# Attention contexts and one- or two-column products issued as four column tiles of 32, in a two-block convolutional kernel on 8 cores

**Profile.** How to read it: one execution, slowest core, us unless ns; L and a number is a source line. 1 busy time by engine, 2 the same in 40 slices (tenths; PEclk the granted TensorE clock), 3 DMA queues, 4 the chain that set the end, 5 groups by cost and what they waited for, 6 DMA issues and landing times.

```text
span 204.1 us, 2872 instructions; the slowest of 8 cores (186.9 to 204.1 us)
## 1 busy us (share of the span) xinstructions
PE 190.2 (93%) x890; PEld 153.9 (75%) x890; DVE 147.0 (72%) x282; ACT 130.2 (64%) x238; POOL 58.3 (29%) x79
## 2 busy tenths in 40 slices
PE   0599999999999999999999999999999999989981
PEld 0589898746985668887888888888889768968670
DVE  0569265431779436998989799899978999885293
ACT  2025210015704467989989796999899978996580
POOL 7398003000114001493232233133133310150250
PEclk9998888678886888888888888888888888899998
DMA  6993000000000000058999889889979992500127
GB/s 146 266 311 107 0 5 0 0 0 3 0 0 2 0 0 5 0 112 154 174 185 192 161 168 193 157 157 181 186 149 193 185 189 54 103 3 0 51 109 251
DMA packets 6350, 21.18 MB, mean 104 GB/s; under 512 B 832, under 2 KB 832, under 8 KB 6208
## 3 DMA queue, kind: packets, MB, share of 16 engines
q0 software_dynamic: 4032, 14.68, 38.1%
q1 hardware_dynamic: 2304, 6.33, 10.1%
HBM read 4.23 MB, written 2.10 MB: 31 GB/s over the span
## 4 chain that ended last, share of the span: by engine, by line
PE 89%; DMA 3%; issue 2%; DVE 2%; ACT 1%; DVEq 1%; SPq 0%; ACTq 0%
PE bank L1616 16%; PE bank L1424 15%; PE bank L1630 14%; PE bank L1595 10%; PE bank L1700 7%; PE bank L1514 6%; PE bank L1691 4%; PE bank L1682 4%; DMA x<-in_x 3%; PE bank L1542 2%; PE bank L1552 2%; PE bank L1533 1%; DVE x L845 1%; PE bank L1574 1%; PE bank L1440 1%
## 5 line engine op out<-in xcount | busy, mean ns | idle before, releaser
L755 DVE SCALAR_TENSOR_TENSOR plane_q<-pad_q,params,plane_q 128x1024 f32<-128x1024 f32 x25 | 30.9, 1276 | 1.1 <-ACT plane_q L1183 1.1
L386 POOL TENSOR_TENSOR ln_rstd<-ln_var,minus_half 128x2 f32<-128x2 f32 x16 | 16.4, 1031 | 32.9 <-DVE ln_var L700 16.6
L1616 PE MATMUL bank<-plane_h_f32r,convT_hi 128*128 128x512 f32 x48 | 21.7, 451 | 0.0
L1616 PE MATMUL bank<-plane_l_f32r,convT_hi 128*128 128x512 f32 x48 | 20.8, 433 | 0.0
L1616 PE MATMUL bank<-plane_h_f32r,convT_lo 128*128 128x512 f32 x48 | 20.8, 433 | 0.0
L1595 PE MATMUL bank<-x,wmid 128*128 128x512 f32 x32 | 20.4, 798 | 0.0
L755 DVE SCALAR_TENSOR_TENSOR plane_g<-pad_k,params,plane_g 128x1024 f32<-128x1024 f32 x15 | 19.2, 1278 | 0.1
L411 POOL DMA_DIRECT2D plane_g<-tap_product x13 | 11.2, 864 | 24.4 <-ACT tap_product L1201 18.6
L1111 ACT ACTIVATE plane_g<-bank,gn_columns 128x512 f32<-128x512 f32 x8 | 5.5, 683 | 19.8 <-DVE gn_columns L640 17.5
L1630 PE MATMUL bank<-pad_hi_v,diag_hi_v 128*128 128x512 f32 x36 | 16.3, 452 | 0.2 <-DVE pad_lo_v L762 0.2
L1700 PE MATMUL bank<-woutT,plane_t 128*128 128x256 f32 x64 | 16.4, 406 | 0.0
(11 more groups left out here) (165 smaller groups left out, 461.6 us busy)
## 6 DMA issues: line engine op xcount, KB each, us to landing
plane_g<-tap_product POOLq DMA_DIRECT2D x13, 512.0 KB, 5.0
plane_t<-tap_product POOLq DMA_DIRECT2D x8, 512.0 KB, 5.0
plane_q<-tap_product POOLq DMA_DIRECT2D x7, 512.0 KB, 4.9
x<-in_x SPq DMA_DIRECT2D x4, 512.0 KB, 8.6
result<-x SPq DMA_DIRECT2D x8, 256.0 KB, 3.0
wmid<-in_w_mid SPq DMA_DIRECT2D x1, 1028.0 KB, 9.9
conv_raw<-in_w_conv SPq DMA_DIRECT2D x1, 768.0 KB, 13.4
woutT<-in_w_outT SPq DMA_DIRECT2D x1, 256.0 KB, 13.2
```

Source lines behind the costliest of these rows:

```text
L386: nc.gpsimd.tensor_tensor(ln[i][n]["rstd"][:, blocks], ln[i][n]["var"][:, blocks], minus_half[:, blocks], ALU.pow).then_inc(done[n][f"ln_r ...
L755: nc.vector.scalar_tensor_tensor(acc, seen, taps[:, COLUMN[name], tap:tap + 1], acc, ALU.mult, ALU.add).then_inc(done[n]["tap_" + name], 1)
L1616: last = mm(bank[:], w[:, k, col:col + P], half(v, k, h), start=i == 0, stop=i == len(parts) - 1)
```

**Timings so far.**

| what | value |
|---|---|
| time, median of 3 | 206.25 us (206.02 to 206.89) |
| profiled execution: its own time / span of its slowest core | 205.81 us / 204.1 us |
| span of the 8 cores | 186.9 to 204.1 us |
| PE busy | 190.2 us, 93% |
| PEld busy (weight loads) | 153.9 us, 75% |
| DVE busy | 147.0 us, 72% |
| ACT busy | 130.2 us, 64% |
| POOL busy | 58.3 us, 29% |

**Task.**

```python
def _L0_conv_ref(input_, ...):            # block 0, with n = images, c = 256, m = 1024 pixels
    f_v, f_k, f_q = (_conv1x1(input_, W, b) for W, b in ((W_v, b_v), (W_k, b_k), (W_q, b_q)))
    A = jnp.einsum('ncm,ndm->ncd', f_v, f_k)
    f_r = jnp.einsum('ncd,ndl->ncl', A, f_q) / HW
    return _conv1x1(f_r, W_r, b_r)

def _L1_conv_ref(fmap, ...):              # block 1, 8 heads of 32 channels
    x = chan_ln(fmap, g_norm)
    q = dwconv3(conv1x1(x, wq1), wq_dw)
    k = dwconv3(conv1x1(x, wk1), wk_dw)
    v = dwconv3(conv1x1(x, wv1), wv_dw)
    q, k, v = map(to_bhnc, (q, k, v))     # one 1024 x 32 matrix for each head
    q = jax.nn.softmax(q, axis=-1) * SCALE
    k = jax.nn.softmax(k, axis=-2)
    context = jnp.einsum('bnd,bne->bde', k, v)      # 32 x 32 for each head
    out = jnp.einsum('bnd,bde->bne', q, context)
    out = jax.nn.silu(out)
    out = conv1x1(out, w_out)
    return chan_ln(out, g_out)

x = x + _L0_conv_ref(_gn(x), ...)         # _gn: group norm, 32 groups of 8 channels
x = x + _L1_conv_ref(_gn(x), ...)
```

**Patch.** A new helper `column` issues one product with one or two streamed columns as four matmuls: each takes 32 columns of the weights and writes the 32 partitions of the bank that belong to them. The six stages named above use it. `context` issues, for each pixel block, four matmuls, one for each head: 32 weight columns of k against that head's 32 columns of v, into the 32 partitions of that head and columns 0 to 31 of the bank, where before there was one of 128 against 128. `context_out` reads the 32 columns four times over (a broadcast) and still writes 128x128 through the mask. Beside this the order of the calls on TensorE, VectorE, ScalarE, GpSimd and in the stores is another one, and the bank tables with it; apart from `ORDER`, `FILLS`, `TAP_BUFFER` and `STORES`, whose contents are permuted, the work in the calls is as it was.

```diff
@@ context_out (VectorE)
-                nc.vector.scalar_tensor_tensor(ctx_sb[n][:, c, :], bank[:, 0:P], krec[n][:, c:c + 1], head_mask[:],
-                                               ALU.mult, ALU.mult).then_inc(emptied[b], 1)
+                by_head = lambda ap: ap.rearrange("p (j e) -> p j e", e=DH)
+                nc.vector.scalar_tensor_tensor(by_head(ctx_sb[n][:, c, :]), bank[:, 0:DH].unsqueeze(1).broadcast_to([P, HPC, DH]),
+                                               krec[n][:, c:c + 1], by_head(head_mask[:]), ALU.mult, ALU.mult).then_inc(emptied[b], 1)
@@ TensorE
+            def column(bank, at, width, weights, moving, start, stop):
+
+                for j in range(P // DH):
+                    rows = slice(j * DH, (j + 1) * DH)
+                    last = mm(bank[rows, at:at + width], weights[:, rows], moving, start=start, stop=stop)
+                return last
...
@@ gn_var
-                mm(bank[:, 0:CC], group_avg[:], gn[n]["spread"], start=True, stop=True).then_inc(filled[b], 1)
+                column(bank, 0, CC, group_avg[:], gn[n]["spread"], True, True).then_inc(filled[b], 1)
@@ zu_products
-                        last = mm(bank[:, d:d + 1], zk, u[:, k:k + 1], start=k == 0, stop=k == CC - 1)
+                        last = column(bank, d, 1, zk, u[:, k:k + 1], k == 0, k == CC - 1)
@@ c_products
-                        last = mm(bank[:, c:c + 1], wvrn[n][:, k, c * P:(c + 1) * P], gz[n][:, k, C:C + 1],
-                                  start=k == 0, stop=k == CC - 1)
+                        last = column(bank, c, 1, wvrn[n][:, k, c * P:(c + 1) * P], gz[n][:, k, C:C + 1], k == 0, k == CC - 1)
@@ stat_mean
-                        last = mm(bank[:, 2 * c:2 * c + 2], aT[n][:, k, c * P:(c + 1) * P], gn[n]["dm"][:, k, :],
-                                  start=k == 0, stop=k == CC - 1)
+                        last = column(bank, 2 * c, 2, aT[n][:, k, c * P:(c + 1) * P], gn[n]["dm"][:, k, :], k == 0, k == CC - 1)
@@ gn_mean1
-                mm(bank[:, 0:CC], group_avg[:], gn[n]["m2"], start=True, stop=True).then_inc(filled[b], 1)
+                column(bank, 0, CC, group_avg[:], gn[n]["m2"], True, True).then_inc(filled[b], 1)
@@ gn_var1
-                    last = mm(bank[:, 0:CC], group_avg[:], gn[n]["squares"][:, h, :], start=h == 0, stop=h == 1)
+                    last = column(bank, 0, CC, group_avg[:], gn[n]["squares"][:, h, :], h == 0, h == 1)
@@ context
                 for k in range(BLK):
-                    last = mm(bank[:, 0:P], kT[n][:, k, c * P:(c + 1) * P], vT[n][:, k, c * P:(c + 1) * P],
-                              start=k == 0, stop=k == BLK - 1)
+                    for j in range(HPC):
+                        head = slice(c * P + j * DH, c * P + (j + 1) * DH)
+                        last = mm(bank[j * DH:(j + 1) * DH, 0:DH], kT[n][:, k, head], vT[n][:, k, head],
+                                  start=k == 0, stop=k == BLK - 1)
@@ the list of TensorE's calls, near its end (one of the permuted lists)
...
+            context(0, 0)
+            v_transpose(1, "v1", 1)
+            context(0, 1)
             attention(0, 2)
-            v_transpose(1, "v1", 1)
             attention(0, 0)
-            context(0, 1)
+            attention(0, 3)
+            attention(0, 1)
...
```

More of the change, by code:

```diff
@@ L103 @@
     ("k_max", 1): [1, 0],
[L104 to L117, removed]
+    ("ln_aggr0", 0): [2, 3, 0, 1],
+    ("ln_aggr0", 1): [2, 0, 3, 1],
+    ("ln_bias0", 0): [3, 2, 0, 1],
+    ("ln_bias0", 1): [2, 0, 3, 1],
+    ("ln_eps1", 0): [2, 3, 1, 0],
+    ("ln_eps1", 1): [2, 3, 0, 1],
+    ("ln_pow0", 0): [2, 3, 0, 1],
+    ("ln_pow0", 1): [2, 0, 3, 1],
+    ("ln_pow1", 0): [2, 3, 0, 1],
+    ("ln_pow1", 1): [2, 3, 0, 1],
+    ("ln_squares1", 0): [2, 3, 1, 0],
+    ("ln_squares1", 1): [2, 3, 0, 1],
+    ("ln_stats0", 0): [2, 3, 0, 1],
+    ("ln_stats0", 1): [2, 0, 1, 3],
     ("product", 0): [
-        ("q1", 0), ("k0", 0), ("v0", 0), ("k0", 1), ("k1", 0), ("v0", 1), ("k1", 1), ("v0", 2), ("k1", 2), ("v0", 3),
+        ("k0", 0), ("q1", 0), ("k0", 1), ("v0", 0), ("k1", 0), ("v0", 1), ("k1", 1), ("v0", 2), ("k1", 2), ("v0", 3),
     ],
     ("product", 1): [
-        ("q1", 0), ("q0", 0), ("q1", 1), ("q0", 1), ("q1", 2), ("q0", 2), ("k0", 0), ("k1", 0), ("k0", 1), ("k1", 1),
-        ("v0", 0), ("k1", 2), ("k0", 2), ("k1", 3), ("v0", 1), ("k0", 3), ("v0", 2), ("v0", 3),
-    ],
[L125 to L129, removed]
+        ("q1", 0), ("q0", 0), ("q1", 1), ("q0", 1), ("q1", 2), ("q0", 2), ("k1", 0), ("k0", 0), ("k1", 1), ("k0", 1),
+        ("k1", 2), ("v0", 0), ("k1", 3), ("k0", 2), ("v0", 1), ("k0", 3), ("v0", 2), ("v0", 3),
+    ],
+    ("q_exp", 0): [2, 0, 1, 3],
+    ("q_exp", 1): [1, 0, 3, 2],
+    ("q_shift", 0): [2, 0, 1, 3],
+    ("q_shift", 1): [3, 1, 0, 2],
+    ("q_sum", 0): [0, 1],
     ("q_sum", 1): [1, 0],
-    ("xln_out", 0): [0, 3, 2, 1],
-    ("xln_out", 1): [0, 2, 1, 3],
+    ("xln_out", 0): [2, 3, 1, 0],
+    ("xln_out", 1): [3, 0, 1, 2],
 }
@@ L412, in add_product @@
                                     accum_op=ALU.add).then_inc(done[n]["added_" + name], 16)
+            clear_hi("v1")
+            clear_pad("k1")
+            clear_lo("v1")
+            clear_pad("q1")
+            diagonals("v1", 0)
+            diagonals("v1", 2)
+            clear_pad("k0")
             clear_pad("v0")
             diagonals("v1", 1)
-            clear_pad("k1")
+            gn_pow(0, 0)
+            gn_pow(0, 1)
+            gn_pow(1, 0)
             clear_pad("q0")
[L418 to L426, removed]
+            ln_pow(0, 0, 2)
             ln_pow(0, 0, 3)
             ln_pow(0, 0, 0)
-            ln_pow(0, 0, 2)
             ln_pow(0, 0, 1)
@@ L851, in _ @@
             gn_stats(0, 3)
+            gn_stats(0, 1)
             gn_aggr(0)
+            mean_out(0)
             gn_deviation(0)
+            gn_variance(0)
             xT_out(0, 0)
-            gn_variance(0)
+            xT_out(0, 1)
+            diagonals_lo("v1", 0)
+            gn_stats(1, 1)
             gn_stats(1, 0)
+            diagonals_lo("v1", 2)
+            xT_out(0, 3)
             xT_out(0, 2)
-            xT_out(0, 3)
+            gn_stats(1, 3)
+            center_out()
             gn_stats(1, 2)
-            gn_stats(1, 1)
             scale_z(0, 1)
-            xT_out(0, 1)
-            center_out()
-            gn_stats(1, 3)
             gn_aggr(1)
-            scale_z(0, 0)
+            conv_weights_lo(1)
             setup_columns()
+            gram_t_out(0)
+            mean_out(1)
             gram_out(0, 1)
+            xT_out(1, 1)
             gn_deviation(1)
-            xT_out(1, 1)
-            xT_out(1, 3)
[L872 to L881, removed]
-            xT_out(1, 2)
[L883 to L887, removed]
+            zu_out(0)
+            xT_out(1, 0)
+            bz_term(0, 1)
+            gn_variance(1)
+            bz_term(0, 0)
+            gz_out(0, 1)
+            gz_out(0, 0)
+            diagonals_lo("v1", 1)
+            a_out(0)
+            conv_weights_lo(0)
+            scale_z(1, 1)
+            c_out(0)
+            stat_mean_out(0)
+            xT_out(1, 3)
+            stat_dev(0)
+            scale_vr(1, 0)
+            xT_out(1, 2)
             gram_out(1, 0)
@@ L890, in _ @@
             gn_bias1(0)
-            gram_out(1, 1)
-            gram_t_out(1)
+            g1_out(0, 2)
             g1_out(0, 3)
+            x2_out(0, 3)
             zu_out(1)
-            bz_term(1, 1)
-            x2_out(0, 1)
             bz_term(1, 0)
             gz_out(1, 1)
+            scale_vr(1, 1)
             gz_out(1, 0)
+            ln_stats(0, 2)
             ln_stats(0, 3)
+            ln_aggr(0, 2)
             ln_aggr(0, 3)
+            bz_term(1, 1)
+            a_out(1)
@@ L902, in _ @@
             ln_stats(0, 0)
-            a_out(1)
+            c_out(1)
             ln_aggr(0, 0)
-            ln_stats(0, 2)
             ln_bias(0, 3)
-            ln_aggr(0, 2)
+            stat_mean_out(1)
+            layer_norm(0, 0, 3)
+            ln_bias(0, 2)
+            ln_bias(0, 0)
+            stat_dev(1)
             ln_stats(0, 1)
-            ln_bias(0, 0)
             ln_aggr(0, 1)
-            c_out(1)
-            layer_norm(0, 0, 0)
+            xln_low(0, 2)
             ln_bias(0, 1)
-            ln_bias(0, 2)
@@ L929, in _ @@
+            ln_stats(1, 2)
+            ln_stats(1, 0)
             depthwise(0, "q0", 0)
-            ln_stats(1, 3)
-            ln_stats(1, 2)
-            ln_aggr(1, 3)
             ln_aggr(1, 2)
             depthwise(0, "q0", 1)
+            ln_aggr(1, 0)
+            depthwise(0, "q0", 2)
+            ln_bias(1, 2)
             ln_stats(1, 1)
-            ln_stats(1, 0)
-            depthwise(0, "q0", 2)
+            depthwise(0, "q0", 3)
+            ln_stats(1, 3)
+            ln_bias(1, 0)
@@ L938, in _ @@
+            depthwise(0, "q0", 4)
+            ln_aggr(1, 3)
+            depthwise(0, "q0", 5)
```

(272 more changed lines are left out.)

311 lines of the change are left out of this document (122 added, 189 removed), and 30 rows, old and new, of tables (FILLS, TAP_BUFFER).

**After the run.** The changed kernel took 201.06 us, the median of six executions that lay at two levels (187.2 and 187.5; 201.0 to 201.5 us), against 206.48 us before (206.0 to 206.9). At equal clock the gain is far smaller.

A forecast was written before the change was run, and what follows sets the result against it. TensorE was taken to bound the kernel on the slowest core. From 206.25 us, contexts -3.5, short products -2.5, switching +1 and more instructions +1 gave 202.25 us; predicted 202.2 us, range 197.5 to 208.0.

The forecast's parts named there:

- the clock was held fixed: Slowest core: granted clock about 0.8, end 204.1 us; cores at 0.990 end at 187.8, so up to some 16 us savable.
- the contexts give 3.5 us: Contexts' product on TensorE, filling 8.6 us: falls by 3.5 us when cut into narrow matmuls on four column tiles.
- the short products 2.5: Short stages on TensorE, the three larger filling 7.8 us together: fall by 2.5 us with column tiles.
- changes between whole and tiled work and more instructions cost 2: TensorE: 1 us for some 16 stretches of switching, 1 us for four times as many instructions in the tiled stages.
- the permuted lists are neutral: Order of calls: no effect, as TensorE had almost no idle time in the middle to lose or win.
- Partial overlap: Tiled stages: four tiles' loads and streams overlap partly; full overlap would shrink 16.4 us by 12.3.
- Nearly one for one: Slowest core: what TensorE saves or spends from the third slice almost to the end moves the end nearly equally.
- The other side: Tiled stages: tiles run serially, four narrow instructions take 25% longer than one wide, adding 4.1 us: 210.4 us; slower 0.21.

**Why the prediction missed: the clock was held fixed and the new lists were put at nothing.**

A low core is here one whose mean granted clock of TensorE is about 0.84; all others had 0.97 or more.

- **What was predicted.** TensorE sets the end on the slowest core; four column tiles overlap in part; the contexts give 3.5 us, the short products 2.5, changes between whole and tiled work and more instructions cost 2; the permuted lists are neutral; so 206.25 becomes 202.25 us.
- **The step that failed: the clock was held fixed, and the lists were taken as neutral.** The prediction read the slowest core's 204.1 us at clock 0.84 and the 187.8 us of a core at 0.99 in the same execution as a measure of how far TensorE could be shortened. It did not ask whether the changed kernel would have low cores at all. Half of the executions of the changed kernel have none and take 187.4 us; those with one take 201.2 us. The kernel before had a low core in 32 of 33 executions recorded by core (206.4 us) and none in one (190.4 us). The ratio of 0.906 compares the first level of one with the second of the other, and the difference of the levels, about 14 to 16 us of 19, is its main part. At equal clock the change brings 5.2 us (206.4 to 201.2) or 3.0 us (190.4 to 187.4), around the 4.0 of the sum. The median of the six executions, 201.06 us, lies near 202.25 only because four of the six had low cores, and that is luck.
- **Main cause of the step between the levels: the new lists, not the tiles.** On the one chip where all three were run, the new lists with whole products had 8 low cores of 48, the tiles in the old lists 34 of 56, and the kernel before 52 of 88. Over all runs it was 36 of 208 in four kernels with the new lists and 240 of 416 in four with the old ones; two kernels in which one call of TensorE was moved are not counted here. What in the lists does it stays open.
- **Main cause at equal clock: the tiles, not the new lists.** With tiles alone and the old order of all calls the kernel took 201.2 us with low cores, as much as the whole change (201.2 us). With the new lists and whole products it took 190.0 to 191.0 us when no core was low, and 204.7 to 207.7 us otherwise, as the kernel before did (190.4 and 206.4 us). On top of the tiles the lists brought 0.9 us on cores at full clock (185.1 to 184.2) and nothing on low ones (198.9 and 199.2).
- **Overlap was under-sized.** Partial overlap was forecast, on the ground that the same 128 weight columns have to be loaded. The contexts fell from 7.9 to 3.0 us at full clock, and from 8.6 to 3.1 at the low one; the six short stages from 9.0 to 4.6 us. That this is four tiles at once was shown by swapping two loops, so that eight products in a row use one tile: same instructions, same work, and 7.6 us in place of 3.0. Leaving out three quarters of the product is worth only the other 0.3 us. The Trainium skill, TensorEngine Tiling (Key Properties), says that different tiles can load weights and multiply in parallel; the trace agrees, with 256 records of 197 to 199 ns in 3.0 or 7.6 us by their order alone. The Trainium skill, TensorEngine Tiling (Instruction Overhead), advises against taking the tiling factor from a dimension that is already small. Here it is taken from the 128 weight columns, and one streamed column does not hinder it: 24 whole records took 2.8 us, 96 narrow ones 1.2 us.
- **But not all TensorE time saved reached the end.** With both kinds of tiles and the old order TensorE's busy time fell by 8.4 us (190.2 to 181.8) on the slowest core, its span by 5.1. The rest turned into waits: TensorE was idle for 1.9 us between 150 and 176 us, where before it never was. "Nearly one for one" was too much; about six tenths came through at the low clock, and on cores at full clock four to five tenths (2.4 us over all executions, 3.2 in the two traced, of the 6.2 by which TensorE's busy time fell, 168.0 to 161.8). On core 2 of the kernel before, at full clock, VectorE was busy for 48.4 us and ScalarE for 47.7 us of the 50 us from 100 to 150 us already; that they hold the end back there is likely and was not tested by making one of them faster.
- **By parts.** On low cores the contexts alone brought 3.0 us at the end (203.8 to 200.8), the short products another 1.9 (to 198.9). Forecast were 3.5 and 2.5, less 2 for costs. In TensorE's busy time the contexts saved 4.9 us and the short products 3.5, all costs of switching and of more instructions already in, so these terms were sized at 4.0 net where 8.4 was measured. Savings put too low and the share that reaches the end put too high nearly cancelled, and that the 5.2 us at the low clock are close to 4.0 is luck.
- **The other side** (tiles one after the other, each with a floor, 210.4 us) did not come; even when made to work one after the other, the contexts took 7.6 us and not more than the 7.9 of the whole products.
- **What stays open.** Which part of the new lists keeps cores at full clock. It is not GpSimd's load at 16 us: moved out of the way in the old lists it left 26 low cores of 48, put back in the new ones 8 of 48. Moving one early call of TensorE in the new lists, so that a wait of 0.29 us near 9 us went and one of 0.27 to 0.73 us near 12 us came, gave 28 of 64; a wait of 0.55 us near 9 us in the old lists gave 22 of 56; both lie between the two groups, on a chip where the kernel before had 64 of 88. The other calls of TensorE in the first 16 us, and those of VectorE and ScalarE, among them the 24 that changed their engine, were not tried.

**What to carry to other kernels.**

Before forecasting from the slowest core, look at the granted clock of every core: if some run at 0.84 and others at 0.99, the kernel has two times, a change is to be costed and compared at each of them, and a new order of calls can shift how often each comes. Float32 products of 128 weight columns with few streamed columns, and products of which only a block diagonal is wanted, are worth cutting into four column tiles if consecutive instructions go round the tiles (contexts 7.9 to 3.0 us); with the tile as the outer loop nearly all of the gain is gone (7.6 us). Count the TensorE time saved, then ask which other engine is nearly full in the same stretch: here 5 of 8 us came through at the low clock, and 2.4 to 3.2 of 6.2 at the full one.

**What the runs showed of the hardware that was not expected.**

- Between 1 and 128 streamed columns a float32 record of 128 weight columns hardly changes its time: 64 records with 128 streamed columns filled 7.9 us (123 ns each) at full clock, and 24 with one column 2.8 us (117 ns each). Spread over four tiles the narrow ones filled 12 to 13 ns each (256 in 3.0 us, 96 in 1.2 us).
